# Eigenvalues of a tridiagonal matrix: four 7-section passes against two passes and a cubic through the characteristic polynomial

### What is the reference?

```
deg = jnp.sum(A, axis=0) + jnp.sum(A, axis=1) - jnp.diagonal(A)      # A: 256 x 256
d_inv_sqrt = jnp.where(deg > 0, jax.lax.rsqrt(deg), 0.0)
L = jnp.diag(deg) - A
L_norm = d_inv_sqrt[:, None] * L * d_inv_sqrt[None, :]
_, U = jnp.linalg.eigh(L_norm)
agg = jnp.einsum('mn,bnd->bmd', U.T, features)                       # 32 x 256 x 128
h = jax.nn.relu(agg @ W1 + b1)
out = h @ W2 + b2
return jnp.einsum('nm,bmd->bnd', U, out)
```

### Which lines change?

The passes after the grid go from four to two (PASSES 5 to 3) and are written out instead of looped. Each counts at 11 points for each of the two eigenvalues instead of 7 (22 points): the 7 inner ones, both ends, and one beyond either end, and only the 7 are used for choosing the section. After the last pass the pivots stay in q: they are clamped, multiplied by halves into 16 products a point, and turned into ratios of the characteristic polynomial at neighbouring points. Four values around the chosen section give a cubic, three Newton steps find its root, and the root is the eigenvalue. The tiles whose width was F become F_MAX = max(30, 22) = 30 wide.

```diff
@@ -16,14 +16,18 @@
 NODES, CH, BATCH = 256, 128, 32
 GRID_POINTS = 30
 MSEC = 7
-PASSES = 5
+EDGES = MSEC + 4
+PASSES = 3
+NEWTON = 3
+ROWS_PER_PRODUCT = 16
+PIVOT_LIMIT, RATIO_LIMIT, NO_ZERO = 1e15, 1e6, 1e-37
 LEVELS = 8
 DEFLATION = 6.8 * 2.0 ** -24
 LAM_LO, LAM_W = -0.01, 2.03
 ZERO_PIVOT = 1e-15
 
 CONSTS = [("ident", T2 * (N + PAD)), ("below", T2 * (N + PAD)), ("above", T2 * N), ("level", T2 * N),
-          ("causal", T2 * N), ("col_index", N), ("row_index", T2), ("sections", MSEC), ("grid", GRID_POINTS), ("ones", P)]
+          ("causal", T2 * N), ("col_index", N), ("row_index", T2), ("sections", EDGES), ("grid", GRID_POINTS), ("ones", P)]
 CONST_W = sum(w for _, w in CONSTS)
 
 
@@ -38,7 +42,7 @@
         "causal": np.where(j <= r, 0.0, -1e30),
         "col_index": np.broadcast_to(j[:, 0], (P, N)), "row_index": r[:, :, 0],
         "grid": np.arange(P)[:, None] * GRID_POINTS + np.arange(GRID_POINTS)[None] + 1,
-        "sections": np.broadcast_to(np.arange(1, MSEC + 1)[None], (P, MSEC)), "ones": np.ones((P, P)),
+        "sections": np.broadcast_to(np.arange(-1, EDGES - 1)[None], (P, EDGES)), "ones": np.ones((P, P)),
     }
     return np.ascontiguousarray(np.concatenate(
         [np.broadcast_to(parts[n], parts[n].shape).reshape(P, -1) for n, _ in CONSTS], 1).astype(np.float32))
@@ -554,24 +558,33 @@
 
 
         F = GRID_POINTS
-        F_CUT = T2 * MSEC
+        F_CUT = T2 * EDGES
+        F_MAX = max(F, F_CUT)
         HALF = N // 2
         CHUNK = 8
         CHUNKS = HALF // CHUNK
         AHEAD = 32
-        q = sb("q", [P, N, F])
+        q = sb("q", [P, N, F_MAX])
         lo = sb("lo", [P, T2])
         width = sb("width", [P, 1])
-        xs = sb("xs", [P, F])
-        nxs = sb("nxs", [P, F])
-        rec = sb("rec", [P, 2, F])
-        neg = sb("neg", [P, 2, CHUNK, F])
-        flags = sb("flags", [P, 2, CHUNK, F])
-        cnt = sb("cnt", [P, F])
+        xs = sb("xs", [P, F_MAX])
+        nxs = sb("nxs", [P, F_MAX])
+        rec = sb("rec", [P, 2, F_MAX])
+        neg = sb("neg", [P, 2, CHUNK, F_MAX])
+        flags = sb("flags", [P, 2, CHUNK, F_MAX])
+        cnt = sb("cnt", [P, F_MAX])
         below_i = sb("below_i", [P, N])
         hit = sb("hit", [P, T2, MSEC])
         nhit = sb("nhit", [P, T2])
         lam = sb("lam", [P, T2])
+        GROUPS = N // ROWS_PER_PRODUCT
+        inv_p = sb("inv_p", [P, GROUPS, T2, EDGES - 1])
+        ratio_p = sb("ratio_p", [P, GROUPS, T2, EDGES - 1])
+        own = sb("own", [P, T2, MSEC + 1])
+        picked = sb("picked", [P, 6, T2, MSEC + 1])
+        ends = sb("ends", [P, 6, T2])
+        falls, root_s, gap, c1, c2, c3, c22, c33, val, slope = (sb(n, [P, T2]) for n in (
+            "falls", "root_s", "section_gap", "c1", "c2", "c3", "c22", "c33", "val", "slope"))
         GRID = P * F + 1
         with nc.Block() as block:
             w_in, w_t, w_c, w_q, w_b = (sem(n) for n in
@@ -623,7 +636,7 @@
                 act.wait_ge(w_q, 3)
                 A_(Wqk[:, :], banks[7][:, 0, 0:CH], ACT.Copy)
                 A_(Wvo[:, :], banks[7][:, 1, 0:CH], ACT.Copy)
-                with nc.scalar.Fori(1, PASSES) as it:
+                for it in range(1, PASSES):
                     fill(it, F_CUT)
 
             @block.gpsimd
@@ -656,7 +669,7 @@
                 pool.wait_ge(w_in, 17 * 16)
                 nc.gpsimd.tensor_tensor(bnat[:, 0, :], bnat[:, 0, :], bnat[:, 1, :], ALU.add).then_inc(w_b, 1)
                 count(F)
-                with nc.gpsimd.Fori(1, PASSES):
+                for _ in range(1, PASSES):
                     count(F_CUT)
 
             @block.tensor
@@ -731,21 +744,100 @@
                 v.tensor_scalar(lo[:, :], banks[0][:, 0, 0:T2], LAM_W / GRID, LAM_LO, ALU.mult, ALU.add)
                 v.tensor_single_scalar(width[:, :], width[:, :], 1.0 / (MSEC + 1), ALU.mult).then_inc(b_i, 1)
                 dve.wait_ge(b_i, 1)
-                with v.Fori(1, PASSES) as it:
+                for it in range(1, PASSES):
                     dve.sem_clear(b_s)
                     ch = Chain(dve, b_s)
                     for t in range(T2):
-                        last = v.tensor_scalar(xs[:, t * MSEC:(t + 1) * MSEC], c["sections"], width[:, :], lo[:, t:t + 1], ALU.mult, ALU.add)
+                        last = v.tensor_scalar(xs[:, t * EDGES:(t + 1) * EDGES], c["sections"], width[:, :], lo[:, t:t + 1], ALU.mult, ALU.add)
                     ch.link(last)
                     counts(it, ch, F_CUT)
                     for t in range(T2):
-                        last = v.tensor_scalar(hit[:, t, :], cnt[:, t * MSEC:(t + 1) * MSEC], c["row_index"][:, t:t + 1], None, ALU.is_le)
+                        last = v.tensor_scalar(hit[:, t, :], cnt[:, t * EDGES + 2:t * EDGES + 2 + MSEC], c["row_index"][:, t:t + 1], None, ALU.is_le)
                     ch.link(last)
                     ch.link(v.tensor_reduce(nhit[:, :], hit[:, :, :], AX.X, ALU.add))
                     ch.link(v.scalar_tensor_tensor(lo[:, :], nhit[:, :], width[:, :], lo[:, :], ALU.mult, ALU.add))
                     ch.link(v.tensor_single_scalar(width[:, :], width[:, :], 1.0 / (MSEC + 1), ALU.mult))
-                for t in range(T2):
-                    last = v.tensor_scalar(lam[:, t:t + 1], width[:, :], (MSEC + 1) / 2.0, lo[:, t:t + 1], ALU.mult, ALU.add)
+                dve.sem_clear(b_s)
+                ch = Chain(dve, b_s)
+                TT, TS, STT = v.tensor_tensor, v.tensor_scalar, v.scalar_tensor_tensor
+                ch.link(TS(q[:, :, 0:F_CUT], q[:, :, 0:F_CUT], PIVOT_LIMIT, -PIVOT_LIMIT, ALU.min, ALU.max))
+                rows = N
+                while rows > GROUPS:
+                    rows //= 2
+                    ch.link(TT(q[:, 0:rows, 0:F_CUT], q[:, 0:2 * rows:2, 0:F_CUT], q[:, 1:2 * rows:2, 0:F_CUT], ALU.mult))
+                ch.link(v.tensor_single_scalar(q[:, 0:GROUPS, 0:F_CUT], q[:, 0:GROUPS, 0:F_CUT], NO_ZERO, ALU.add))
+                p_at = q[:, 0:GROUPS, 0:F_CUT].rearrange("p g (t s) -> p g t s", t=T2)
+                for t in range(T2):
+                    last = ch.mark(v.reciprocal(inv_p[:, :, t, :], p_at[:, :, t, 0:EDGES - 1]))
+                ch.reach(last)
+                for t in range(T2):
+                    last = ch.mark(TT(ratio_p[:, :, t, :], inv_p[:, :, t, :], p_at[:, :, t, 1:EDGES], ALU.mult))
+                ch.reach(last)
+                ch.link(TS(ratio_p[:, :, :, :], ratio_p[:, :, :, :], RATIO_LIMIT, -RATIO_LIMIT, ALU.min, ALU.max))
+                groups = GROUPS
+                while groups > 1:
+                    groups //= 2
+                    ch.link(TT(ratio_p[:, 0:groups, :, :], ratio_p[:, 0:groups, :, :], ratio_p[:, groups:2 * groups, :, :], ALU.mult))
+
+                for t in range(T2):
+                    last = ch.mark(TS(own[:, t, :], c["sections"][:, 1:MSEC + 2], nhit[:, t:t + 1], None, ALU.is_equal))
+                ch.reach(last)
+                x_at = xs[:, 0:F_CUT].rearrange("p (t s) -> p t s", t=T2)
+                cnt_at = cnt[:, 0:F_CUT].rearrange("p (t s) -> p t s", t=T2)
+                here, S = ratio_p[:, 0, :, :], MSEC + 1
+                for n, values in enumerate((here[:, :, 0:S], here[:, :, 1:S + 1], here[:, :, 2:S + 2], x_at[:, :, 1:S + 1], x_at[:, :, 2:S + 2],
+                                            cnt_at[:, :, 1:S + 1])):
+                    last = ch.mark(TT(picked[:, n, :, :], values, own[:, :, :], ALU.mult))
+                ch.reach(last)
+                ch.link(v.tensor_reduce(ends[:, :, :], picked[:, :, :, :], AX.X, ALU.add))
+                before, p1, after, left, right, below_left = (ends[:, n, :] for n in range(6))
+
+                ch.link(v.reciprocal(before, before))
+                ch.link(TT(after, after, p1, ALU.mult))
+                ch.link(TT(c2[:, :], p1, before, ALU.add))
+                ch.link(TS(c2[:, :], c2[:, :], 0.5, -1.0, ALU.mult, ALU.add))
+                ch.link(STT(c3[:, :], p1, -3.0, after, ALU.mult, ALU.add))
+                ch.link(TT(c3[:, :], c3[:, :], before, ALU.subtract))
+                ch.link(TS(c3[:, :], c3[:, :], 1.0 / 6.0, 0.5, ALU.mult, ALU.add))
+                ch.link(STT(c1[:, :], p1, -1.0, c2[:, :], ALU.add, ALU.subtract))
+                ch.link(TT(c1[:, :], c1[:, :], c3[:, :], ALU.subtract))
+                v.tensor_single_scalar(c22[:, :], c2[:, :], 2.0, ALU.mult)
+                v.tensor_single_scalar(c33[:, :], c3[:, :], 3.0, ALU.mult)
+                v.tensor_single_scalar(falls[:, :], p1, 0.0, ALU.is_lt)
+                ch.link(TS(root_s[:, :], p1, 0.0, -1.0, ALU.min, ALU.mult))
+                ch.link(v.tensor_single_scalar(root_s[:, :], root_s[:, :], 1.0, ALU.add))
+                ch.link(v.reciprocal(root_s[:, :], root_s[:, :]))
+                ch.link(TT(val[:, :], c["row_index"], below_left, ALU.is_gt))
+                ch.link(TT(root_s[:, :], root_s[:, :], val[:, :], ALU.subtract))
+                ch.link(TT(root_s[:, :], root_s[:, :], falls[:, :], ALU.mult))
```

(28 more changed lines are left out.)

### Where does the old version spend its time?

One profiled execution on the slowest core, in us unless ns is written; L12 is line 12 of the kernel. 1 busy time (PEld: TensorE's weight loads), 2 busy tenths in 40 slices (PEclk: granted clock), 3 DMA queues, 4 the chain that ended last, 5 costly groups with the idle time before them and its releaser, 6 DMA issues. The chain is left out here.

```text
span 2621.4 us, 39790 instructions
## 1 busy us (share of the span) xinstructions
PE 1774.8 (68%) x10972; PEld 1519.4 (58%) x10972; DVE 1913.7 (73%) x10217; ACT 852.8 (33%) x2704; POOL 255.7 (10%) x367
## 2 busy tenths in 40 slices
PE   6888888999999300000005047689899898999987
PEld 6887888888888200000004036568777776877876
DVE  6888888888888899898899967744453635546354
ACT  2333333344444300000001025434444353444534
POOL 0000000000000242232222002200000101001010
PEclk9999999999999655555557568899999999999999
DMA  0000000000000100000000002100000000000000
GB/s 28 1 2 1 2 1 2 2 2 1 2 2 2 54 0 0 1 0 1 1 0 1 1 9 64 56 9 14 3 16 0 16 0 16 16 0 16 0 8 8
DMA packets 23017, 23.25 MB, mean 9 GB/s; under 512 B 1584, under 2 KB 19664, under 8 KB 22736
## 3 DMA queue, kind: packets, MB, share of 16 engines
q1 hardware_dynamic: 20304, 13.15, 1.7%
q0 software_dynamic: 2560, 8.39, 1.0%
HBM read 13.15 MB, written 8.39 MB: 8 GB/s over the span
## 5 line engine op out<-in xcount | busy, mean ns | idle before, releaser
L275 PE MATMUL bank<-const 128*128 128x128 f32 x2404 | 376.8, 285 | 2.5 <-PEq L149 2.5
L275 PEld LDWEIGHTS bank<-const 128*128 128x128 f32 x2404 | 311.9, 193 | 2.6 <-issue 2.5
L709 DVE SCALAR_TENSOR_TENSOR q<-rec,nb,q 128x14 f32<-128x14 f32 (+1 forms) x1270 | 276.8, 257 | 0.0
L1452 ACT ACTIVATE gate<-bank,gbias 128x128 f32<-128x128 f32 (+3 forms) x576 | 208.8, 433 | 180.7 <-PE bank L1407 134.0
L705 DVE RECIPROCAL rec<-q 128x14 f32<-128x14 f32 (+1 forms) x1270 | 247.8, 237 | 11.8 <-DVE q L709 1.4
L816 PE MATMUL bank<-tq,const 128*128 128x1 f32 x2 | 0.6, 362 | 367.0 <-DVEq L896 367.0
L816 PEld LDWEIGHTS bank<-tq,const 128*128 128x128 f32 x2 | 0.5, 313 | 367.1 <-DVEq L896 367.1
L304 PE MATMUL bank<-R,A 128*128 128x128 f32 x1278 | 186.4, 277 | 1.3 <-DVE A L486 0.4
L1393 PE MATMUL bank<-hcur,WihT 128*128 128x128 f32 (+2 forms) x768 | 182.1, 399 | 0.0
L304 PEld LDWEIGHTS bank<-R,A 128*128 128x128 f32 x1278 | 163.3, 192 | 3.9 <-DVE A L486 3.9
L1393 PEld LDWEIGHTS bank<-hcur,WihT 128*128 128x128 f32 x768 | 151.9, 200 | 18.8
(11 more groups left out here) (365 smaller groups left out, 4036.8 us busy)
## 6 DMA issues: line engine op xcount, KB each, us to landing
xnext<-in_x SPq DMA_DIRECT2D x16, 256.0 KB, 3.1
x_scratch<-x1out POOLq DMA_DIRECT2D x16, 256.0 KB, 3.6
xin<-x_scratch SPq DMA_DIRECT2D x16, 256.0 KB, 2.7
out<-yout POOLq DMA_DIRECT2D x16, 256.0 KB, 2.8
const<-in_consts SPq DMA_DIRECT2D x1, 1495.5 KB, 6.3
adjN<-in_adj SPq DMA_DIRECT2D x1, 256.0 KB, 6.5
wqkv<-in_L_gnn_Wqkv SPq DMA_DIRECT2D x1, 192.0 KB, 7.1
W<-in_L_gnn_W SPq DMA_DIRECT2D x2, 64.0 KB, 3.0
```

What stands on the lines that cost most here:

```text
L275: mm(banks[7][:, 0, 0:P], ones, ident1, start=True, stop=True)
L709: done[side] = ch.mark(v.scalar_tensor_tensor(q[:, r, 0:points], rec[:, side, 0:points], nb2[:, max(r, r + side):max(r, r + side) + 1], q[ ...
L1452: A_(gate[g][k][:, 0:width_], fl(banks[4 * g + k])[:, 0:width_], ACT.Tanh if k == G_ else ACT.Sigmoid, bias=gbias[:, (p - 1) * GATES + k:( ...
```

### How fast was the old version?

| | before |
|---|---|
| time, median of 3 runs | 2623.09 us |
| profiled execution: time / span | 2623.09 us / 2621.4 us |
| TensorE (PE) busy | 1774.8 us, 68% |
| VectorE (DVE) busy | 1913.7 us, 73% |
| ScalarE (ACT) busy | 852.8 us, 33% |
| GpSimd (POOL) busy | 255.7 us, 10% |
| mean granted TensorE clock | 0.867 |

### What happened to the run time?

Faster: a run takes 5.5% less time than it did.

The changed kernel takes 2478.33 us (median of 4 runs, 2477.25 to 2480.57) against 2622.40 us before (4 runs): ratio 0.9453, 95% interval 0.9436 to 0.9469.

A forecast was written before the change was run, and what follows sets the result against it. The prediction took one serial VectorE chain to bound the stage: 365.4 us less about 205 for two passes and 29 for added work saves 131 us off 2623.1, giving 2491 us, range 2482 to 2501.

The forecast's parts named there:

- The main cause: Refinement stage: passes form one serial chain on VectorE with no other engine working ahead, so savings come off the end in full.
- The loops: Start of each refinement loop turn on VectorE: written-out passes should not have the 3.15 us wait.
- The slower outcome that the prediction named: Written-out VectorE code arrives too slowly: 42 waits like the 3.15 us one give 2625 us; chance of slower 0.01.
- The price of a 22-point pass: Refinement pass, fill to count: about 100.5 us, halfway between 86.6 us at 14 points and 114.5 us at 30.
- The cubic: VectorE work behind the last pass: bulk work 12.3 us, reciprocals 2.2 us, 77 small operations 15 us, together about 29 us.
- The section work around the passes: Between count and next fill: 4.8 us a looped pass, less the 3.15 us wait, counted as 1.8 us a pass.
- TensorE's clock: TensorE's granted clock, already low through the refinement stretch, should rise again after it as before.

### Why was the prediction wrong?

**The main cause, which it had right.** The forecast was 2491 us, with a range from 2482 to 2501; measured are 2478.33 us. It held that each refinement pass is a serial chain of VectorE steps with nothing to overlap, so that two passes fewer come off the end in full. They do. The traces give the whole account of the stage between the first refinement fill and the next block, one part of the change at a time:

| step | stage | difference |
|---|---|---|
| four passes of 14 points in a loop | 365.4 us | |
| the same four passes written out | 355.5 us | -9.9 |
| two passes of 14 points written out | 177.7 us | -177.8 |
| two passes of 22 points written out | 196.9 us | +19.3 |
| the cubic behind them (the change) | 220.8 us | +23.9 |

The loss of two passes is worth 177.8 us; the eight more points a pass and the cubic take 43.2 us of it back; writing out adds 9.9 us. The sum, 144.5 us, agrees with the 144.1 us by which the time fell, from 2622.40 to 2478.33 us, ratio 0.9453 (0.9436 to 0.9469). The stages behind take 1245 us in both. So the prediction failed in the size of two terms of its sum, and not in its mechanism.

**The loops: right.** It said that the written-out passes would not have the 3.15 us wait at the loop's turn. With the four passes of before written out and nothing else changed, the wait goes and the time falls from 2623.94 to 2612.93 us, while a pass takes 86.3 us from fill to count against 86.6 in the loop. The wait belongs to the turn, not to the instructions: three turns cost 9.3 us, and the written-out passes show no such wait. The Trainium skill, Runtime: NRT & Kernel Launch, section "Instruction fetch mechanics", says that a taken branch to code outside the fetched window makes the sequencer wait for a fetch, while straight code is fetched ahead. The trace agrees: in each of the three waits, 1.0 to 1.5 us after its start, the queue that carries instructions moved one packet, of 22 in the whole stage, and written out it moved 18 with no wait of VectorE beside them. That the wait is a fetch was not isolated by a run, and the loops of all three engines were written out together. The slower outcome that the prediction named, written-out code that arrives too slowly, did not occur.

**The price of a 22-point pass: too high by 4.8 us a pass, 9.6 us in all.** This is the larger of the two terms that failed. The forecast took the middle between a 14-point pass (86.6 us) and the 30-point grid pass (114.5 us), 100.5 us; measured are 95.7 us. The grid pass was not at fault: with 30 points in the refinement passes they take 113.7 us. The cost of a point is not constant: eight points more cost 9 us a pass from 14 to 22 and 18 us from 22 to 30. The chunks of eight rows show where it went: they take 5.27, 5.78 and 6.88 us at 14, 22 and 30 points, so the middle of the outer two, 6.08, is 0.30 us too high in each of 16 chunks, 4.7 of the 4.8 us. The larger part is the plain step, two reciprocals and two multiply-adds: it takes about 0.57, 0.63 and 0.735 us, and against the middle, 0.65 us, that is 0.02 us a step, or near 3 us over 127 steps. The rest lies in the pairs of multiply-adds that run beside GpSimd's work. Beside its addition a pair takes 0.80, 0.87 and 1.14 us at 14, 22 and 30 points, so that the middle is 0.1 us too high in each of 15 chunks; and at 14 points alone a second pair of most chunks, beside GpSimd's comparisons, takes up to 0.48 us instead of 0.37, which raised the price of a 14-point pass too. Why the reciprocals of a step cost less per point between 14 and 22 than above was not tried.

**The cubic: too high by 4.8 us.** This is the other term that failed: the work behind the last pass took 24.2 us. The forecast of 29 us priced every element of the bulk work at the 1.06 ns of a two-tensor operation and the 77 small operations at 0.2 us each. The clamp of 5,632 elements took 3.09 us, 0.55 ns an element, where 1.06 ns would make 6.0 us. The groups of VectorE in the changed kernel put it beside the first product:

```profile
L763 DVE TENSOR_SCALAR q<-q 128x5632 f32<-128x5632 f32 x1 | 3.1, 3093 | 0.1
L767 DVE TENSOR_TENSOR q<-q 128x2816 f32<-128x2816 f32 x1 | 3.1, 3092 | 0.0
```

The Trainium skill, VectorE: DVE Perf Modes, section "Mode 2×_2P — use both read ports for one tensor", says that a float32 operation of one tensor in SBUF with constants runs at two elements a cycle and one of two tensors at one. The trace agrees: the first product, 2,816 elements from two inputs, took 3.09 us, the same as a clamp of twice as many. In all, the clamp, the products and the addition behind them took 9.8 us where 12.3 was counted, and the reciprocals the 2.2 us counted. The 77 small operations took 12.2 us where 15 was counted, 0.16 us each, because independent ones start every 0.08 us (1222.67 and 1222.75 us in the trace) where dependent ones start every 0.20 (1222.48 and 1222.67). That this work is paid in full was right: without it the stage is 23.9 us shorter.

**The rest.** The section work around the passes was 1.2 us more than counted, because the forecast took a wait of 3.15 us out of each of the four looped passes, while the trace of before has three such waits, 9.3 us in all: what is left is 2.4 us a pass, not the 1.8 counted. The turn to the next block, 0.5 us, was left out, so the stage missed by 9.6 + 4.8 - 1.2 - 0.5 = 12.7 us. Both large errors were prices taken high, and the range was set for errors that do not add: it began 9 us below the forecast. TensorE's clock played no part, as forecast: TensorE does nothing in the refinement, which ran at a granted clock of 0.50 in both kernels, its lower level, 1.2 GHz; the 135 us ahead of it, with 8 us of TensorE work, had 0.53, and in the last 915 us of both it was 0.99.

### What carries over to other kernels?

Where a stage is one engine's chain of small dependent operations, count steps, not elements: two passes fewer saved 178 us, and widening the other two by eight points cost 19 us. A price between two measured widths needs a third: here the line through 14 and 30 points was 5% high at 22, twice over. Price each kind of operation from a row of its own kind, and let the range hold the sum of errors that all lean the same way.

### What did the runs show of the hardware?

- A loop's turn on VectorE cost about 3.1 us where the body is some 520 instructions; written out, the next instruction started 0.15 us after the last.
- The reciprocal is the operation whose time follows the width: 219, 257 and 307 ns for one at 14, 22 and 30 points, 1.13 us for 160 elements, some 6 ns for each element more; a multiply-add with two tensors took 257, 250 and 255 ns at the same widths, means that hold the slower ones beside GpSimd.
- A multiply-add pair that takes 0.36 us took 0.87 us beside GpSimd's addition at 22 points and 1.14 us at 30. The Trainium skill, SBUF — State Buffer, section "Who interferes with whom", says that a VectorE operation with two inputs in SBUF contends with a GpSimd operation that reads SBUF. The rows beside the addition agree; beside GpSimd's comparisons, which read SBUF too, a pair kept its 0.36 us at 22 points and 0.37 at 30, and only at 14 points took up to 0.48. No run took GpSimd's work away.
